# State scan of a four-layer sequence kernel: input products formed by TensorE in two row halves, C's rows by DMA, four states of one batch per step

## What was changed

A step now takes four states of 256 tokens (one batch) of one channel chunk: again 1024 elements and 64 steps, eight for each batch. For each batch TensorE turns dt*u (tokens on partitions) and computes B with tokens on partitions; ScalarE copies both to SBUF; VectorE writes for each state two stacks of 64x64 diagonals of B. The input of a step is then, for each block of 128 tokens, the product of 64 rows of the turned dt*u with the diagonals of two states, eight matmuls of 64 rows and 128 columns, written to PSUM, in two parts with the sum over states of an earlier step between them. Rows of C are written to DRAM before the scan and read back by DMA, broadcast to 128 partitions, for four states at a time. Decays go to SBUF in a ring of three; the inputs share a ring of three PSUM buffers with the turned tiles; the output sum has two PSUM buffers. The split of B and C into bf16 parts, the selectors, and GpSimd's share of the inputs are gone.

```diff
-        bc = sb("bc", [128, N], bf16, keep2)
-        sel = sb("sel", [128, 2 * NS, 128], bf16, keep2)
+        unit = sb("unit", [128, SUB], f32, keep2)
+        c_rows = nc.dram_tensor("c_rows", (B, NS, T), f32, kind="Internal").ap()
...
-                            last = pe.matmul(Pb[h][:, k:k + BANK], xbc3[:, c2 * 128:(c2 + 1) * 128], uk,
+                            last = pe.matmul(Pb[h][0:2 * NS, k:k + BANK], mat("xbc", c2, 2 * NS), uk,
...
-                    pe.wait_ge(s["r1"], h + 1)
+                    pe.wait_ge(s["bc1"], h + 1)
...
-                act.activation(bc[:, toks(h)], Pb[h][:, :], ACT.Copy).then_inc(s["bc1"], 1)
+                act.activation(bcrow[:, toks(h)], Pb[h][0:2 * NS, :], ACT.Copy).then_inc(s["bc1"], 1)
...
-            def below_leading(h):
...
+                FOUR_N = 4
+                GROUPS_N = NS // FOUR_N
+                PER_BATCH = GROUPS_N * CH
+                STEPS = B * PER_BATCH
+                WIDE = FOUR_N * T
+                TB = T // 128
+                CRING = 3
...
-                RING = 4
-                bu, hst, hc = ring("bu", RING, WIDE), ring("hst", RING, WIDE), ring("hc", RING, WIDE)
+                RING, DRING, BANKS = 4, 3, 3
+                hst, hc, dA, cs = ring("hst", RING, WIDE), ring("hc", RING, WIDE), ring("dA", DRING, WIDE), ring("cs", CRING, WIDE)
+                turned = ring("turned", 2, TB * (DI + NS))
+                diag = [sb(f"diag{p}", [128, TB, NS, SUB], f32, on) for p in range(2)]
+                bu = [ps(f"bu{p}", [128, WIDE], f32, on) for p in range(BANKS)]
+                Py = [ps(f"Py{p}", [128, CH * T], f32, on) for p in range(2)]
...
+                FILLS = [("prep", 0)]
+                for t in range(STEPS):
+                    b, k = divmod(t, PER_BATCH)
+                    if k == 3 and b + 1 < B:
+                        FILLS.append(("prep", b + 1))
+                    FILLS.append(("step", t))
+                AT = {what: f for f, what in enumerate(FILLS)}
+                def banks_of(what):
+                    return bu[AT[what] % BANKS]
...
+                        src = c_rows[b, g * FOUR_N:(g + 1) * FOUR_N, :].rearrange("n t -> (n t)").unsqueeze(0)
+                        sp.dma_start(cs[k % CRING][:, :], src.to_broadcast([128, WIDE])).then_inc(s_c[k % CRING], 16)
...
-                    def spread_b(t):
...
+                    def prepare(b):
+                        to = banks_of(("prep", b))
+                        banks_free(("prep", b))
+                        if b == BH:
+                            pe.wait_ge(s_dtu, CH)
+                        for i in range(TB):
+                            n = slice(b * T + i * 128, b * T + (i + 1) * 128)
+                            for c in range(CH):
+                                pe.transpose(to[:, i * DI + c * 128:i * DI + (c + 1) * 128], dtu[c][:, n], ident[:, :])
+                        for i in range(TB):
+                            n = slice(b * T + i * 128, b * T + (i + 1) * 128)
+                            at = TB * DI + i * NS
+                            for c in range(CH):
+                                last = pe.matmul(to[:, at:at + NS], u[c][:, n], mat("xbc", c, 2 * NS)[:, 0:NS],
+                                                 start=(c == 0), stop=(c == CH - 1), skip_group_check=True)
+                        last.then_inc(s_prep, 1)
+                    def inputs(t, part):
+                        b, g, c = of_step(t)
+                        to = banks_of(("step", t))
+                        if part == 0:
+                            banks_free(("step", t))
+                            if t % PER_BATCH == 0:
+                                pe.wait_ge(s_diag, b + 1)
+                        else:
+                            pe.wait_ge(s_half, 2 * (t + 1))
+                        by_state = to[:, :].rearrange("p (n t) -> p n t", t=T)
+                        for i in range(TB):
+                            for r in range(2):
+                                half = (part + r) % 2
+                                rows_ = slice(r * SUB, (r + 1) * SUB)
+                                at = i * 128 + r * SUB
+                                n = slice(g * FOUR_N + 2 * half, g * FOUR_N + 2 * half + 2)
+                                ins = pe.matmul(by_state[:, 2 * half:2 * half + 2, at:at + SUB],
+                                                turned[b % 2][rows_, i * DI + c * 128:i * DI + (c + 1) * 128],
+                                                diag[b % 2][rows_, i, n, :], start=True, stop=True, skip_group_check=True)
+                                if i == TB - 1:
+                                    ins.then_inc(s_half if part == 0 else s_bu, 1)
...
                     def add_up(t):
-                        pe.wait_ge(s_hc, t + 1) if t < STEPS - 1 else pe.wait_ge(s_lasthc, 1)
-                        for c in range(CH):
-                            last = pe.matmul(Py[:, c * BANK:(c + 1) * BANK], ident[:, :], hc[t % RING][:, c * BANK:(c + 1) * BANK],
+                        b, g, c = of_step(t)
+                        pe.wait_ge(s_hc, t + 1)
+                        for n in range(FOUR_N):
+                            last = pe.matmul(Py[b % 2][:, c * T:(c + 1) * T], ident[:, :], hc[t % RING][:, n * T:(n + 1) * T],
                                              start=False, stop=True, skip_group_check=True)
                         last.then_inc(s_y, 1)
...
+                    LAG = 2
+                    prepare(0)
+                    for part in range(2):
+                        for t in range(LAG):
+                            inputs(t, part)
                     open_sum(0)
                     for t in range(STEPS):
-                        q, n = divmod(t, NS)
...
+                        b, k = divmod(t, PER_BATCH)
+                        ahead = t + LAG
+                        if ahead < STEPS:
+                            before = AT[("step", ahead)] - 1
+                            if FILLS[before][0] == "prep":
+                                prepare(FILLS[before][1])
+                            inputs(ahead, 0)
+                        if t >= LAG:
+                            add_up(t - LAG)
+                        if ahead < STEPS:
+                            inputs(ahead, 1)
+                        if k == 1 and b:
+                            open_sum(b)
+                        if k == 4 and b:
+                            output_projection(b - 1)
...
                     def decay(t):
-                        q, n = divmod(t, NS)
-                        if t == 2 * NS:
+                        b, g, c = of_step(t)
+                        if t == PER_BATCH * BH:
                             act.wait_ge(s_fresh, CH)
-                        if t >= 2:
...
+                        if t >= DRING:
+                            act.wait_ge(s_h, t - DRING + 1)
+                        for n in range(FOUR_N):
+                            at = c * NS + g * FOUR_N + n
+                            act.activation(dA[t % DRING][:, n * T:(n + 1) * T], dt[c][:, toks_of(b)], ACT.Exp,
+                                           scale=acoef[:, at:at + 1]).then_inc(s_dA, 1)
+                    def out_of_psum(b):
+                        act.wait_ge(s_prep, b + 1)
+                        if b >= 2:
+                            act.wait_ge(s_bu, 2 * (b - 1) * PER_BATCH)
+                        act.activation(turned[b % 2][:, :], banks_of(("prep", b))[:, 0:TB * (DI + NS)], ACT.Copy).then_inc(s_turned, 1)
...
-                    def input_of(t):
...
+                    def diagonals(b):
+                        dve.wait_ge(s_turned, b + 1)
+                        if b >= 2:
+                            dve.wait_ge(s_bu, 2 * (b - 1) * PER_BATCH)
+                        of_b = turned[b % 2][:, TB * DI:TB * (DI + NS)]
+                        dve.tensor_tensor(diag[b % 2][:, :, :, :].rearrange("p i n s -> p (i n) s"),
+                                          unit[:, :].unsqueeze(1).to_broadcast([128, TB * NS, SUB]),
+                                          of_b.unsqueeze(2).to_broadcast([128, TB * NS, SUB]), ALU.mult).then_inc(s_diag, 1)
...
+                    diagonals(0)
                     for t in range(STEPS):
-                        q, n = divmod(t, NS)
-                        if t + 1 < STEPS and not on_pool(t + 1):
-                            input_of(t + 1)
+                        b, k = divmod(t, PER_BATCH)
                         scan(t)
-                        if q and n == 1:
...
+                        if k == 3 and b:
+                            times_silu_z(b - 1)
+                        if k == 3 and b + 1 < B:
+                            diagonals(b + 1)
+                        if k == 5 and b:
+                            into_x(b - 1)
...
-                    def share_of_inputs(t):
...
+                    for t in range(STEPS):
+                        b, g, c = of_step(t)
```

(178 more changed lines are left out.)

65 lines of the change are left out of this document (6 added, 59 removed).

## The computation

```python
x_in, z = jnp.split(xz, 2, axis=-1)                       # 256 channels each
u = silu(causal_conv(x_in))
dt_r, B, C = jnp.split(u @ x_proj_w.T, [64, 80], axis=-1)  # 16 states
dt = softplus(dt_r @ dt_proj_w.T + dt_proj_b)
A = -jnp.exp(A_log)
def step(h, inp):
    dt_t, B_t, C_t, u_t = inp
    dA = jnp.exp(dt_t[:, :, None] * A)
    h = h * dA + (dt_t * u_t)[:, :, None] * B_t[:, None, :]
    return h, jnp.einsum('bdn,bn->bd', h, C_t)
y = (ys + u * D_param) * silu(z)
out = y @ out_proj_w.T
```

## Where the time went without the edit

| | us |
|---|---|
| median of 3 runs | 586.58 |
| lowest and highest | 582.36, 587.15 |
| profiled execution | 592.37 |
| span of its profile | 590.6 |
| busy in the span: TensorE | 487.0 |
| VectorE | 428.2 |
| ScalarE | 332.6 |
| GpSimd | 253.9 |

### One profiled run, no edit

One profiled execution on the slowest core, in us unless ns is written; L12 is line 12 of the kernel. 1 busy time (PEld: TensorE's weight loads), 2 busy tenths in 40 slices (PEclk: granted clock), 3 DMA queues, 4 the chain that ended last, 5 costly groups with the idle time before them and its releaser, 6 DMA issues. The chain is left out here.

```text
span 590.6 us, 6836 instructions
## 1 busy us (share of the span) xinstructions
PE 487.0 (82%) x2227; PEld 229.6 (39%) x2227; DVE 428.2 (73%) x524; ACT 332.6 (56%) x493; POOL 253.9 (43%) x189
## 2 busy tenths in 40 slices
PE   4998999988947777977788788787599999989975
PEld 2585377533312222322233232234145455545531
DVE  2573484374689989899999999947675787878513
ACT  3547654886457655566566666347034555556736
POOL 2321110540129999699889979759000000000000
PEclk9999999899958998899999999999555997989988
DMA  3300000000000000000000000004511122211001
GB/s 111 138 1 2 0 1 0 2 0 0 0 1 1 0 1 0 1 0 1 1 1 0 1 0 2 0 0 133 147 53 52 33 56 52 52 39 56 3 0 72
DMA packets 12223, 14.94 MB, mean 25 GB/s; under 512 B 2481, under 2 KB 9505, under 8 KB 12066
## 3 DMA queue, kind: packets, MB, share of 16 engines
q1 hardware_dynamic: 8442, 11.64, 6.8%
q10 hardware_dynamic: 3752, 2.93, 1.7%
HBM read 9.94 MB, written 4.19 MB: 24 GB/s over the span
## 5 line engine op out<-in xcount | busy, mean ns | idle before, releaser
L1045 POOL TENSOR_TENSOR hc<-hst,cs 128x1024 f32<-128x1024 f32 x63 | 147.2, 2358 | 21.9 <-DVE hst L996 15.4
L996 DVE TENSOR_TENSOR_SCAN hst<-dA,bu 128x1024 f32<-128x1024 f32 x64 | 144.8, 2280 | 2.2 <-ACT dA L953 2.2
L905 PE MATMUL Py<-hc,ident 128*128 128x512 f32 x256 | 124.7, 614 | 10.7 <-POOL hc L1045 10.7
L953 ACT ACTIVATE dA<-dt,acoef 128x512 f32<-128x512 f32 x128 | 83.2, 683 | 42.0 <-DVE hst L996 38.3
L1453 DVE TENSOR_REDUCE mx<-S 128x2 f32<-128x512 f32 x128 | 84.6, 685 | 28.5 <-PE S L1315 27.0
L1434 ACT ACTIVATE E<-S 128x1024 f32<-128x1024 f32 x64 | 65.3, 1024 | 66.8 <-PE S L1383 66.7
L905 PEld LDWEIGHTS Py<-hc,ident 128*128 128x128 f32 x256 | 48.3, 194 | 61.3 <-issue 36.4
L1315 PE MATMUL S<-kst,qst 67*128 67x256 bf16 x256 | 59.1, 321 | 8.5 <-DMA kst<-k_parts 7.0
L985 DVE TENSOR_TENSOR bu<-dtu,Pbb 128x1024 f32<-128x1024 f32 x48 | 57.6, 1201 | 5.9 <-PE Pbb L894 5.9
L1383 PE MATMUL S<-qst,kst 99*128 99x256 bf16 x256 | 54.6, 304 | 6.3 <-DMA qst<-nmT 6.3
L966 ACT ACTIVATE cs<-Pcb 128x512 f32<-128x512 f32 x64 | 37.9, 591 | 37.9 <-PE Pcb L900 27.7
(11 more groups left out here) (249 smaller groups left out, 717.0 us busy)
## 6 DMA issues: line engine op xcount, KB each, us to landing
w<-a_w SPq DMA_DIRECT2D x1, 1396.0 KB, 6.0
qst<-q_parts SPq DMA_DIRECT2D x14, 96.0 KB
kst<-k_parts SPq DMA_DIRECT2D x14, 96.0 KB
xT<-a_x SPq DMA_DIRECT2D x2, 512.0 KB, 6.5
out<-xT SPq DMA_DIRECT2D x4, 256.0 KB, 2.0
qst<-q_parts SPq DMA_DIRECT2D x14, 64.0 KB
kst<-k_parts SPq DMA_DIRECT2D x14, 64.0 KB
q_parts<-qpart SPq DMA_DIRECT2D x3, 256.0 KB, 2.3
```

The source lines that it names most:

```text
L905: last = pe.matmul(Py[:, c * BANK:(c + 1) * BANK], ident[:, :], hc[t % RING][:, c * BANK:(c + 1) * BANK], start=False, stop=True, skip_gro ...
L953: act.activation(dA[t % 2][:, c * BANK:(c + 1) * BANK], dt[c][:, q * BANK:(q + 1) * BANK], ACT.Exp, scale=acoef[:, c * NS + n:c * NS + n + ...
L996: dve.tensor_tensor_scan(hst[t % RING][:, :], dA[t % 2][:, :], bu[t % RING][:, :], 0.0, ALU.mult, ALU.add).then_inc(s_h, 1)
L1045: pool.tensor_tensor(both(hc[t % RING]), both(hst[t % RING]), over_chunks(cs[t % RING]), ALU.mult).then_inc(s_hc, 1)
```

## A guess before measuring

TensorE was to bound the scan: sums 1.8, inputs 1.1 and turning, opening and projection 0.4 make 3.3 us a step, 3.35 with changes of array; 214 us for 64 steps, 7 us more than now, so 596 us, range 566 to 645.

## On the chip

Change in run time: +2.8%.

The changed kernel takes 602.69 us (median of 4 runs, 599.88 to 607.71) against 586.87 us before (4 runs): a ratio of 1.0281, with a 95% interval of 1.0172 to 1.0390. The change made the kernel about 16 us slower. The profiled execution took 599.88 us, its span 598.2 us.

What follows compares the result with a forecast made beforehand.

Steps and rivals of the forecast that it cites:

- the two row halves would run at once: State scan, TensorE: input matmuls on separate halves of the array overlap, so inputs take 1.1 us instead of 2.1 to 2.3.
- the inputs at 1.1 us a step: State scan, TensorE: eight f32 matmuls of 128 columns, sixteen records, half of 2.1 to 2.3 us if the halves overlap.
- 4.2 us a step and 650 us if not: State scan, TensorE: if the halves run in series, a step takes 4.2 us and the kernel about 650 us.
- some loss at the changes between half and whole array: State scan, TensorE: switching between half and whole array raises the step from 3.3 to 3.35 us.
- The sums over states: State scan, TensorE: as many columns as before, 1.98 us in one burst, some 1.8 us a step in a stream.
- Opening, projection and turning: State scan, TensorE: together they add about 0.4 us a step.
- The dropped splitting and the longer start of the scan: Before and at the start of the scan: the saving and the added time cancel within 2 us.
- VectorE's floor: State scan: if TensorE falls under 2.9 us, VectorE's 2.7 us a step binds and the kernel takes about 563 us.

## Looking back

### Why the prediction was right, and where its sum was off

The prediction said that TensorE would take the pace over from VectorE, that the two row halves would run at once, and that the kernel would be slower: 596 us, range 566 to 645. It took 602.69, 16 us more than before instead of 9. The mechanism held; single terms of the sum did not, and part of their errors cancelled.

**Main cause.** TensorE became the only limit of the scan. In a 50 us stretch it is busy for 50.00 us, about 40 before, and a batch of eight steps takes exactly the 28.23 us that TensorE's bursts add up to. Before, 8 steps of 3.235 us, set by VectorE, were 25.9. From the first to the last scan this is 11.4 us more. With half of the sums over states left out and all else in place, the kernel took 563.2 us instead of 602.7 and VectorE set the pace, at 23.15 us a batch: no ring, no broadcast and not ScalarE held it.

**The halves overlap.** The forecast priced the inputs at 1.1 us a step on the condition that the halves run at once, and gave 4.2 us a step and 650 us if not. In the trace the input matmuls start in pairs 7 ns apart, one pair every 112 ns, 0.90 us a step. With all of them put on the same 64 rows they come one by one, a batch takes 35.30 us, 4.41 a step, and the kernel took 667.4 us, some 6 us of it probably from a lower clock at the start of the scan. (The forecast's own terms, 1.8 + 2.2 + 0.4, add up to 4.4 and not to its 4.2.) Issuing one half's matmuls before the other's does not undo the overlap (600.9 us, 28.77 us a batch). The Trainium skill, "TensorEngine Tiling (Array Packing)", section Key Properties, says that different tiles can execute weight loads and matmuls in parallel; the pairs of the trace agree.

**The mis-sized term: changes between half and whole array.** The step of the sum that failed is "some loss at the changes between half and whole array", which was given 0.05 us a step. It is 0.2 us for each change, 0.39 us in every step, and three more pairs of changes a batch for the opening, the projection and the turning: 22 changes, 4.4 us of the 28.23. That was measured three ways. In the trace the first intervals after a change are 0.1 us long beyond the pace, on either side. With the sum over states cut in two around the inputs, 10 more changes a batch made it 30.26 us, 0.20 each. With opening and projection moved next to the sums, four changes fewer made it 27.44 us, again 0.20 each, and the 64 scans took 209.7 instead of 215.2 us. The same section of the Trainium skill says that a change of tiling mode, unlike a change of tile, drains TensorE. It gives no time; that such a change costs something the trace bears out, with 0.2 us. Without any such cost a batch would be 28.23 - 4.4 = 23.8 us, below the old 25.9 and just above the 23.15 at which VectorE would bind. By this estimate, which no run tested whole, the changes turned a possible gain of some 17 us, 8 x (25.9 - 23.8), into a loss.

**The other terms.** The sums over states stream at 8 x 0.216 = 1.73 us (forecast 1.8) and the inputs at 0.90 (forecast 1.1), both a little lower. Opening, projection and turning, without their changes, are (1.26 + 1.26 + 1.58 - 3 x 0.39) / 8 = 0.37 us a step (forecast 0.4). TensorE's sum is 3.53 us a step against the 3.35 of the forecast. So the changes were 0.5 us a step too low, at 4.4 / 8 = 0.55 instead of 0.05, and the other terms together 0.3 too high. That the forecast came within 7 us of the time is in part luck: its 1.1 us for the inputs was half of what bursts on the whole array took in the trace of before, eight records in 1.16 us, whose first interval is 0.21 us where the others are 0.11. The scans are 3.42 us apart on average, (391.4 - 176.2) / 63, since the first inputs are made before the first scan, the last sums stand over until after the last, and only seven of the eight batches have an opening, a projection and a turning in between.

**What was to cancel.** The dropped splitting and the longer start of the scan were let cancel within 2 us. They did not quite: the first scan comes 2.6 us later. The part after the last scan, which the forecast did not mention, is 2.6 us shorter and made up for it by chance.

**VectorE's floor.** The forecast had 2.7 us a step for VectorE, and 563 us as the time if it were the limit. The limit measured with half of the sums is 2.89 us, since the diagonals take 4.14 to 4.29 us instead of 2.4, and the kernel then took 563.2 us, with fewer sums left over at its end too. That the times agree is chance: 2.7 us for each of 64 steps instead of 3.235 would have given 586.6 - 34.2 = 552 us, not 563.

**What stays open.** The trace shows 11.4 us more in the scan; the medians differ by 15.8. The layer after it, which the change does not touch, took 197.1 us in the profiled execution and 200.9 before, and single runs spread from 582 to 591 and from 600 to 608 us. The granted clock of TensorE has a part in this spread: the four executions of the changed kernel took 599.9 and 600.5 us at a mean clock, over the whole execution, of 0.930 and 0.933, 604.9 and 607.7 at 0.922 and 0.920. It also differs between the two traces, in the scan itself, 0.97 before and 1.00 after, so before's scan may be a little long in its trace. No run separates this; the other 4 us are within the spread and were not followed up.

### What to carry to other kernels

Before moving work to an engine with idle time, add up that engine's whole period with the new work in it: here 50 us of 50 were used, although the overlap of the halves had already halved the price of the inputs. Set the gain of small matmuls on halves of the array against the changes between half and whole array that they bring: here the overlap saved 0.88 us a step and the changes, at 0.2 us each, cost 0.55. Keep the bursts long, and put all whole-array work of a step side by side: with the opening and the projection beside the sums the 64 scans took 209.7 us instead of 215.2. To learn whether an engine is the limit or merely full, take some of its work away and see which engine fills up next.

### What the runs showed of the hardware

The 0.1 us that a burst of f32 matmuls loses at its first interval is not bound to half arrays. In the trace of before, the four 512-column records of a sum take 1.98 us after a gap of 0.17 us, with a first interval of 0.53 us instead of 0.43, and 1.88 us where they follow a bf16 product on the whole array without a gap:

```profile
203.09 1.88 PE L905 MATMUL Py<-hc,ident 128*128 128x512 f32 x4
...
303.81 1.98 PE L905 MATMUL Py<-hc,ident 128*128 128x512 f32 x4 [0.17 <-POOL hc L1045]
```

So a change between half and whole array looks like a gap that empties TensorE; this reading was not tested by itself.

The order in which matmuls on two halves are issued mattered little: with four records of one half ahead of four of the other, the other half's started 14 ns after the first, and the period grew by 0.54 us a batch only.

The diagonals, a VectorE product of two SBUF tiles with 2048 elements per partition, took 2.29 us where GpSimd was idle and 4.14 us, six times of eight, where a GpSimd product had begun 0.36 us earlier. VectorE's timeline beside GpSimd's product from 296.12 to 298.48 us:

```profile
295.90 0.67 DVE L1034 TENSOR_TENSOR u<-Py,zs 128x512 f32<-128x512 f32 x1
296.49 4.15 DVE L1017 TENSOR_TENSOR diag<-unit,turned 128x2048 f32<-128x2048 f32 x1
300.56 4.45 DVE L1026 TENSOR_TENSOR_SCAN hst<-dA,bu 128x1024 f32<-128x1024 f32 x2
```

From the end of GpSimd's product to that of the diagonals are 2.16 us, about the 2.29 of the undisturbed one, so it looks as if it waited for the product to end. The Trainium skill, "SBUF — State Buffer", section "SBUF: two separate sides", says that a VectorE operation with two SBUF inputs and a GpSimd operation that reads SBUF lock a shared port pair for a whole instruction, and the later one blocks; the trace agrees. The one write of the diagonals that was left shows the other order. It began at 185.41 us, when a GpSimd product had only 0.24 us to go, and took 2.39 us; the next GpSimd product, begun at 185.64, then took 4.37 us, the longest of all 64:

```profile
185.41 2.39 DVE L1017 TENSOR_TENSOR diag<-unit,turned 128x2048 f32<-128x2048 f32 x1
L1064 POOL TENSOR_TENSOR hc<-hst,cs x64: 2346/2358/4374, 178.6 to 393.8; 128x1024 f32<-128x1024 f32 x64
```

The scans, with one input from PSUM, kept their 2.28 us beside GpSimd.
